# Attention and ternary feed-forward block: the sixth pair's low half on VectorE, folded weights one pair later, powers ahead of a low half, bias in bf16 pieces, high halves first on the queue

## Chip, cores and metric

One core of one Trainium2 chip. The metric is the device time of an execution in microseconds, as the median of several runs. Times inside the kernel come from one profiled execution, counted from the start of its span.

## What is computed

x has 4 sequences of 1024 tokens with 128 channels. Both branches read the layer-normalised xn, and their outputs are added to x:

```
xn = layernorm(x)
Wm = W_attn + (A @ B);  xa = xn @ Wm.T                # 3 x 128 channels
xa = batchnorm(xa) * gamma + beta;  q, k, v = split(xa)
y  = softmax(causal(q @ k.T / sqrt(C))) @ v
y  = y @ W_proj.T @ (W_proj + pA @ pB).T
h  = gelu(xn @ Wq_fc.T);  h = layernorm(h) * ln_w + ln_b     # 512 wide
f  = h @ Wq_pf.T                                      # Wq: signs and zeros by a threshold
out = x + y + f
```

## The kernel before

**Tiles.** 4096 tokens are 32 tiles of 128. The feed-forward branch goes in 16 *pairs* of tiles (k = 0 to 15), attention in 19 *units* (k = 16 to 34) of up to eight 128 x 128 blocks of scores. Pairs and units share buffers and code: each gives a 128 x 1024 array e32 (gelu or exp), which is split into an f16 high half (ScalarE, `g_high` L460 or `exps` L538) and an f16 low half e32 - high (GpSimd, `split_low` L350, L359). SP's queue transposes both halves by DMA (`transposed` L280) into eT. TensorE then multiplies eT by the weights (`ffn_down` L921: high by w_hi and w_lo, low by w_hi) or by the values (`attend_values` L1016). VectorE adds the result, scaled, to x_sb (`ffn_finish` L645 and L651, `finish` L764). The last three units are transposed by TensorE instead.

**Order.** Each engine runs its own list, written out by hand. Most lists follow `STREAM`: pairs 5 to 11, then pairs 12 to 15 alternating with `qu` 0 to 3 (queries and values of four tiles each), then units with `qu` 4 to 7 between them. With step k of the stream the engines also do the "back" part of k - 5 (`AHEAD`): TensorE the products of k - 5, VectorE its finish. A step of a pair on TensorE is `ffn_up(2k, 2k+1)` (L878, L879), then `ffn_down(k - 5)`. Step k of a pair on VectorE is `f_stats(k)` (mean and variance of gelu, L639, L643), then `ffn_finish(k - 5)`. ScalarE does two gelus and the high half.

**Buffers.** e32 and e_split have 4 buffers: gelu of pair k waits for the low half of k - 4, and the low half of k for the transpose of k - 4. eT has 6: the transpose of k waits for the product of k - 6. `ffn_down(m)` waits for `ffn_finish(m - 2)`, whose PSUM bank it takes over.

**The folded weights.** The attention weights depend on batch statistics. The chain is: `norm_sums` (VectorE, L697), the bn chain (GpSimd behind the low half of pair 4, L395 to L404), `scaled_weights` (ScalarE, L507, at k = 8), `folded_weights` (TensorE at the end of k = 8, L970 to L976, which also makes the bias row from ln_b), `weight_maxima` (VectorE at the end of k = 8, L707 to L711), `maxima_across` (TensorE in k = 9, L982), `weight_scales` (VectorE, L717 to L728), `split_weights` (ScalarE at k = 10: m_hi, u_hi_w, four copies of the bias, the column of u_hi), `weights_low` (VectorE at k = 10, L733, L735). `queries(0)` (TensorE behind k = 11, L988) waits for all of it.

**Powers.** `ffn_finish` of four pairs needs f_rs, the inverse deviations, from `inverse_std` (GpSimd, L366 to L368), which comes behind the low halves of pairs 3, 7, 11 and 15.

**SP's queue.** It issues high k, low k, high k + 1, low k + 1 and so on. Each issue waits, in order, for its half and for its eT buffer.

Of the kernel before, what the change touches and what calls it, by code (L numbers as in the profile page):

```python
# [7 lines left out]
ALU = mybir.AluOpType  # L8
# [3 lines left out]
P = 128  # L12
BATCH, T, C, R, H = 4, 1024, 128, 64, 512
TOKENS = BATCH * T
NT = TOKENS // P
GT = 4
# [31 lines left out]
AHEAD = 5  # L48
SUM_COL = 129
# [29 lines left out]
def block_kernel(nc, x_d, w_d, lora_d, out_d):  # L79
    x_v = x_d.rearrange("b (n p) c -> p (b n) c", p=P)  # L80
    out_v = out_d.rearrange("b (n p) c -> p (b n) c", p=P)
    with ExitStack() as ctx:
# [3 lines left out]
        def sem(name):  # L86
# [28 lines left out]
        wq_pf = sb("wq_pf", [P, HC, C], F16)  # L115
        wq_pf32 = sb("wq_pf32", [P, HC, C])
# [4 lines left out]
        ffn_scale = sb("ffn_scale", [P, 2])  # L121
        wm = sb("wm", [P, 3, C])
        wmT = sb("wmT", [P, 3 * C])
        woT = sb("woT", [P, C])
        two_proj = sb("two_proj", [P, C])
# [11 lines left out]
        bias4 = sb("bias4", [P, GT, C])  # L137
# [7 lines left out]
        f_r = sb("f_r", [P, NT])  # L145
# [33 lines left out]
        wm_done, pf32_done = sem("wm_done"), sem("pf32_done")  # L179
# [3 lines left out]
        h_done, gelu_done, fst_done, fmv_done, fr_done, ffin_done = (  # L183
            sem("h_done"), sem("gelu_done"), sem("fst_done"), sem("fmv_done"), sem("fr_done"), sem("ffin_done"))
# [8 lines left out]
            sem("s_done"), sem("nb_done"), sem("ehi_done"), sem("exp_done"), sem("elo_done"))  # L193
        eT_hi_in = [sem(f"eT_hi_in{k}") for k in range(ET_BUFS)]
# [78 lines left out]
        def _(sp):  # L273
# [6 lines left out]
            def transposed(k, part, ready, arrived):  # L280

                wait(sp, used_done, k + 1 - ET_BUFS)
                sp.wait_ge(ready, k + 1)
# [25 lines left out]
        def _(pool):  # L309
# [37 lines left out]
            ln_norm(4)  # L347
            ln_norm(5)
# [13 lines left out]
            def inverse_std(half):  # L362

                at = slice(2 * GT * half, 2 * GT * (half + 1))
                pool.wait_ge(fmv_done, 2 * GT * (half + 1))
                seq.link(nc.gpsimd.tensor_scalar(f_arg[:, at], f_mv[:, at, 1], LN_EPS, None, ALU.add))  # L366
                seq.link(nc.gpsimd.tensor_tensor(f_r[:, at], f_arg[:, at], neg_half[:, 0:2 * GT], ALU.pow))
                nc.gpsimd.tensor_scalar(f_rs[:, at], f_r[:, at], ffn_scale[:, 0:1], None, ALU.mult).then_inc(fr_done, 1)  # L368

            def bias_add(g):  # L370

                pool.wait_ge(ffin_done, GT * (g + 1))
                pool.wait_ge(bias_done, GT + 2)
                nc.gpsimd.tensor_tensor(x_sb[:, bass.ds(GT * g, GT), :], x_sb[:, bass.ds(GT * g, GT), :], bias4[:],
                                        ALU.add).then_inc(badd_done, 1)

            for k in range(NK - 2):
                split_low(k)
# [5 lines left out]
                if k < NF and k % 4 == 3:  # L384
                    inverse_std(k // 4)
# [5 lines left out]
                if k == 4:  # L391
# [13 lines left out]
                    seq.settle()  # L405
                if k == 9:
# [12 lines left out]
        def _(act):  # L419
# [25 lines left out]
            def gelu(n):  # L445
# [3 lines left out]
                if t == 0:  # L449
                    wait(act, elo_done, m + 1 - E_BUFS)  # L450
# [11 lines left out]
            def combined_weights():  # L462

                act.wait_ge(two_mm, 1)
                nc.scalar.activation(wm[:].rearrange("p j c -> p (j c)"), banks[:, 4, 0:3 * C], ACT.Copy).then_inc(wm_done, 1)
                nc.scalar.activation(two_proj[:], banks[:, 4, 3 * C:4 * C], ACT.Copy).then_inc(two_done, 1)
# [43 lines left out]
            def split_weights():  # L510
# [630 lines left out]
```

## Time and profile before

| | us |
|---|---|
| median of 3 runs | 136.61 (136.46 to 136.9) |
| the profiled execution | 136.17 |
| its span | 134.4 |
| busy: TensorE | 122.3 (91%) |
| busy: VectorE, ScalarE, GpSimd | 109.0, 111.0, 108.3 (81 to 83%) |
| transposing DMAs, issue to landing | 64 of them, median 3.4 |

The granted clock of TensorE is full from 20 us on. A DMA issue is shown by the time for which SP is busy with it; its landing comes later. A timeline row gives the start, the time, the engine, line and operation, out<-in, the count, and in brackets the idle time before it with what ended that. A matmul's row ends later than the next one starts, since matmuls are pipelined: the distance between starts is what one costs. The other engines' rows overlap their neighbours a little in the same way.

### The profile page before, as it was taken

To read this page: it belongs to the slowest core of one execution; us is meant where nothing else is said; L and a number is where in the kernel's file an instruction comes from. 1 tells how busy PE (TensorE), PEld (TensorE's weight loads), DVE (VectorE), ACT (ScalarE), POOL (GpSimd) and SP (SyncE) were. 2 spreads that over 40 slices of the span, in tenths; PEclk is the share of its full clock that TensorE was granted. 3 is DMA by queue.
4 is the path that set the end of the run, shared out by engine and by line. 5 is a ranking of instruction groups with operands and counts; after the bars stand their busy time and mean duration, and the time that the engine had idled before them with its cause. 6 is when DMAs were issued, how large, how long until landed. Compare 5 with 4: busy or idle time off the path is not lost.

```text
span 134.4 us, 3844 instructions
## 1 busy us (share of the span) xinstructions
PE 122.3 (91%) x1377; PEld 98.7 (73%) x1377; DVE 109.0 (81%) x370; ACT 111.0 (83%) x182; POOL 108.3 (81%) x104
## 2 busy tenths in 40 slices
PE   5959988899795899999999999999999999998980
PEld 5859766678485677777777877886778868887970
DVE  0798999999694779998996794995995997896870
ACT  4079899989986789999959989999979979999500
POOL 4397649999999999999999999887988989887000
PEclk9977999999999999999999999999999999999999
DMA  4998004199976799999999997999999999999945
GB/s 128 273 306 293 0 0 83 29 172 183 155 139 112 139 130 226 195 140 198 195 105 243 189 174 156 192 128 185 190 129 217 230 156 194 193 142 228 261 123 157
DMA packets 76386, 22.47 MB, mean 167 GB/s; under 512 B 67856, under 2 KB 76048, under 8 KB 76368
## 3 DMA queue, kind: packets, MB, share of 16 engines
q1 hardware_dynamic: 75616, 21.71, 91.1%
q10 hardware_dynamic: 752, 0.52, 1.2%
q8 instruction: 11, 0.18, 0.5%
q14 instruction: 7, 0.06, 0.1%
HBM read 3.35 MB, written 2.10 MB: 41 GB/s over the span
## 4 chain that ended last, share of the span: by engine, by line
PE 61%; POOL 12%; DVE 10%; DMA 5%; issue 5%; ACT 4%; POOLq 0%; ACTq 0%
PE banks L1046 6%; PE banks L1010 5%; PE banks L1012 5%; PE banks L1011 5%; PE banks L1036 5%; PE banks L1037 5%; PE banks L929 4%; PE banks L934 4%; PE banks L930 4%; POOL e_split L359 3%; DMA eT<-e_split 3%; DVE ln_st L612 3%; DMA x_sb<-x_dram 2%; PE banks L878 2%; PE banks L879 2%
## 5 line engine op out<-in xcount | busy, mean ns | idle before, releaser
L359 POOL TENSOR_TENSOR e_split<-e,e_split 128x1024 f16<-128x1024 f32 x33 | 70.0, 2133 | 6.0 <-ACT e L538 5.6
L756 DVE TENSOR_REDUCE nmax<-banks 128x1 f32<-128x1024 f32 (+7 forms) x32 | 22.9, 750 | 7.9 <-PE banks L1013 7.9
L538 ACT ACTIVATE e_split<-banks,nbias,amax 128x1024 f16<-128x1024 f32 (+7 forms) x32 | 25.4, 843 | 4.6 <-DVE nbias L760 4.4
L538 ACT ACTIVATE e<-banks,nbias,amax 128x1024 f32<-128x1024 f32 (+7 forms) x32 | 25.5, 851 | 0.0
L639 DVE BATCH_NORM_STATS2 fst<-e 128x6 f32<-128x512 f32 x32 | 20.4, 680 | 1.8 <-ACT e L452 1.8
L1036 PE MATMUL banks<-u_hi,eT 128*128 128x129 f16 x144 | 19.6, 220 | 0.0
L1037 PE MATMUL banks<-u_lo,eT 128*128 128x128 f16 x144 | 19.6, 219 | 0.0
L452 ACT ACTIVATE e<-banks 128x512 f32<-128x512 f32 x32 | 17.3, 595 | 0.7 <-PE banks L879 0.7
L460 ACT ACTIVATE e_split<-e 128x1024 f16<-128x1024 f32 x16 | 17.0, 1060 | 0.4
L929 PE MATMUL banks<-w_hi,eT 128*128 128x128 f16 x112 | 15.5, 219 | 1.0 <-DVE x_sb L651 1.0
L1010 PE MATMUL banks<-xT_hi,qT_hi 128*128 128x512 f16 (+3 forms) x48 | 15.6, 325 | 0.0
L1011 PE MATMUL banks<-xT_lo,qT_hi 128*128 128x512 f16 (+3 forms) x48 | 15.6, 325 | 0.0
L930 PE MATMUL banks<-w_lo,eT 128*128 128x128 f16 x112 | 15.5, 219 | 0.0
L1012 PE MATMUL banks<-xT_hi,qT_lo 128*128 128x512 f16 (+3 forms) x48 | 15.4, 326 | 0.0
L1036 PEld LDWEIGHTS banks<-u_hi,eT 128*128 128x128 f16 x144 | 14.1, 98 | 0.8
L1037 PEld LDWEIGHTS banks<-u_lo,eT 128*128 128x128 f16 x144 | 14.0, 98 | 0.0
L1046 PE MATMUL banks<-u_hi,eT 128*128 128x129 f16 x144 | 13.4, 220 | 0.4 <-DMA eT<-e_split 0.4
L438 ACT ACTIVATE xn_ring<-x_sb,ln_nb,ln_r 128x128 f32<-128x128 f32 x21 | 9.0, 489 | 5.2 <-POOL ln_nb L331 5.1
L929 PEld LDWEIGHTS banks<-w_hi,eT 128*128 128x128 f16 x112 | 10.9, 98 | 3.0 <-DVE x_sb L651 2.0
L329 POOL TENSOR_TENSOR ln_r<-ln_arg,neg_half 128x4 f32<-128x4 f32 (+1 forms) x6 | 7.3, 1221 | 6.5 <-DVE ln_arg L619 5.1
L878 PE MATMUL banks<-wq_fc,xT_hi 128*128 128x512 f16 x32 | 12.2, 380 | 0.3 <-ACT e L452 0.3
L879 PE MATMUL banks<-wq_fc,xT_lo 128*128 128x512 f16 x32 | 12.1, 379 | 0.0
(169 smaller groups left out, 309.2 us busy)
## 6 DMA issues: line engine op xcount, KB each, us to landing
x_sb<-x_dram SPq DMA_DIRECT2D x4, 256.0 KB, 4.5
x_sb<-x_dram SPq DMA_DIRECT2D x2, 512.0 KB, 6.9
eT<-e_split SPq DMA_TRANSPOSE x64, 3.4
out_dram<-x_sb SPq DMA_DIRECT2D x4, 256.0 KB, 2.7
w_sb<-w_dram SPq DMA_DIRECT2D x1, 775.0 KB, 7.8
out_dram<-x_sb SPq DMA_DIRECT2D x1, 512.0 KB, 3.6
w_sb<-w_dram SPq DMA_DIRECT2D x1, 256.0 KB, 5.2
out_dram<-x_sb ACTq DMA_DIRECT2D x1, 256.0 KB, 3.0
```

Source lines behind the costliest of these rows:

```text
L359: nc.gpsimd.tensor_tensor(e_split[:, buf, 1, 0:width(k)], e32[:, buf, 0:width(k)], e_split[:, buf, 0, 0:width(k)], ALU.subtract).then_inc( ...
L538: last = nc.scalar.activation(to[:, P * first:P * (first + i + 1)], scores_of(a, first, i + 1), ACT.Exp, bias=nbias[:, a % S_BUFS, s:s + 1 ...
L639: nc.vector.bn_stats(fst[:, n, :], e32[:, m % E_BUFS, H * t:H * (t + 1)]).then_inc(fst_done, 1)
L756: seq.mark(nc.vector.tensor_reduce(nmax[:, k % S_BUFS, s:s + 1], scores_of(k, first, i + 1), axis=AXX, op=ALU.max, negate=True))
L929: mm(to, eT[:, buf, 0, HC * t + c, :], w_hi[:, c, :], start=(c == 0), stop=False)
L930: mm(to, eT[:, buf, 0, HC * t + c, :], w_lo[:, c, :], start=False, stop=False)
L1010: mm(to, qT_hi[:, query], xT_hi[:, keys], start=opens, stop=False, skip_group_check=True)
L1011: mm(to, qT_hi[:, query], xT_lo[:, keys], start=False, stop=False, skip_group_check=True)
L1012: mm(to, qT_lo[:, query], xT_hi[:, keys], start=False, stop=hi < end, skip_group_check=True)
L1036: mm(to, eT[:, buf, 0, first + j, :], u_hi[:, n, 0:SUM_COL], start=(j == 0), stop=False)
L1037: mm(to[:, 0:C], eT[:, buf, 0, first + j, :], u_lo[:, n, :], start=False, stop=False)
L1046: last = mm(to, eT[:, buf, 1, first + j, :], u_hi[:, n, 0:SUM_COL], start=False, stop=(j == i))
```

## The change

- The low half of pair 5 is made by VectorE, behind `norm_sums` in step 5. GpSimd leaves it out. Everyone who waits for a low half does so through `wait_low`.
- `norm_sums` moves from ahead of step 5 to the end of it, in front of that low half.
- f_arg, with the scale folded in, is made by VectorE at the end of `f_stats` of pairs 3, 7, 11 and 15. `inverse_std` on GpSimd is the power alone. For pairs 4 to 15 it is moved ahead of the low halves of pairs 6, 10 and 14.
- `scaled_weights`, `folded_weights`, `weight_maxima`, `maxima_across`, `weight_scales` and `split_weights` come one pair later. `maxima_across` is behind `ffn_down` in step 10. On VectorE `weight_maxima` comes ahead of the finish in step 9, and `weight_scales` behind `f_stats` in step 10.
- ln_b is split into three bf16 pieces by four operations on GpSimd, between the last two `ln_norm` blocks. The bias row takes 12 bf16 products instead of 4 in f32, and ScalarE's f32 copy of wq_pf is gone.
- One copy of the bias is kept and broadcast. wm and two_proj are copied in one operation. The column of u_hi moves to GpSimd behind the low half of pair 15.
- SP issues high k + 1 ahead of low k, for all k.

```diff
+LOWS_ON_DVE = [5]
...
+        def wait_low(eng, k):
+
+            if k in LOWS_ON_DVE:
+                eng.wait_ge(elo_dve_done, LOWS_ON_DVE.index(k) + 1)
+            elif k >= 0:
+                eng.wait_ge(elo_done, k + 1 - sum(m < k for m in LOWS_ON_DVE))
...
+            transposed(0, 0, eT_hi_in)
             for k in range(end):
-                if k < end - 2:
-                    transposed(k, 0, ehi_done, eT_hi_in)
-                if k >= end - 3 and k + 1 < end:
-                    transposed(k + 1, 0, ehi_done, eT_hi_in)
-                transposed(k, 1, elo_done, eT_lo_in)
+                if k + 1 < end:
+                    transposed(k + 1, 0, eT_hi_in)
+                transposed(k, 1, eT_lo_in)
...
+            pool.wait_ge(w_in, 16)
+            seq.link(nc.gpsimd.tensor_copy(lnb_part[:, 0, :], lnb_c))
+            seq.link(nc.gpsimd.tensor_tensor(lnb_rest[:], lnb_c, lnb_part[:, 0, :], ALU.subtract))
+            seq.link(nc.gpsimd.tensor_copy(lnb_part[:, 1, :], lnb_rest[:]))
+            nc.gpsimd.tensor_tensor(lnb_part[:, 2, :], lnb_rest[:], lnb_part[:, 1, :], ALU.subtract).then_inc(lnb_done, 1)
             ln_norm(5)
...
-                pool.wait_ge(fmv_done, 2 * GT * (half + 1))
-                seq.link(nc.gpsimd.tensor_scalar(f_arg[:, at], f_mv[:, at, 1], LN_EPS, None, ALU.add))
-                seq.link(nc.gpsimd.tensor_tensor(f_r[:, at], f_arg[:, at], neg_half[:, 0:2 * GT], ALU.pow))
-                nc.gpsimd.tensor_scalar(f_rs[:, at], f_r[:, at], ffn_scale[:, 0:1], None, ALU.mult).then_inc(fr_done, 1)
+                pool.wait_ge(farg_done, half + 1)
+                nc.gpsimd.tensor_tensor(f_rs[:, at], f_arg[:, at], neg_half[:, 0:2 * GT], ALU.pow).then_inc(fr_done, 1)
...
             for k in range(NK - 2):
-                split_low(k)
+                if GT < k < NF and k % GT == 2:
+                    inverse_std(k // GT)
+                if k not in LOWS_ON_DVE:
+                    split_low(k)
...
-                if k < NF and k % 4 == 3:
-                    inverse_std(k // 4)
+                if k == GT - 1:
+                    inverse_std(0)
...
+                if k == NF - 1:
+
+                    pool.wait_ge(m_scale, 1)
+                    nc.gpsimd.tensor_scalar(u_hi[:, :, C:C + 1], xs_col[:].unsqueeze(2), amax[:, 7:8], None, ALU.mult).then_inc(ucol_done, 1)
...
-                for t in range(GT):
-                    nc.scalar.activation(bias4[:, t, :], banks[:, PREP_BANK, 257:257 + C], ACT.Copy).then_inc(bias_done, 1)
-                nc.scalar.activation(u_hi[:, :, C:C + 1], xs_col[:].unsqueeze(2), ACT.Copy, scale=amax[:, 7:8]).then_inc(ucol_done, 1)
+                nc.scalar.activation(bias_row[:], banks[:, PREP_BANK, 257:257 + C], ACT.Copy).then_inc(bias_done, 1)
...
-                    if k == 8:
+                    if k == 9:
                         scaled_weights()
-                    if k == 10:
+                    if k == 11:
                         split_weights()
                     ffn_front(k)
-                    if k == 5:
-                        act.wait_ge(wq_pf_done, 1)
-                        nc.scalar.activation(wq_pf32[:], wq_pf[:], ACT.Copy).then_inc(pf32_done, 1)
...
+                if m % 4 == 3:
+                    at = slice(2 * m - 6, 2 * m + 2)
+                    seq.settle()
+                    dve.wait_ge(fmv_done, 2 * m + 2)
+                    nc.vector.tensor_scalar(f_arg[:, at], f_mv[:, at, 1], LN_EPS, ffn_scale[:, 2:3],
+                                            ALU.add, ALU.mult).then_inc(farg_done, 1)
+
+            def split_low(k):
+
+                buf = k % E_BUFS
+                if k >= E_BUFS:
+                    dve.wait_ge(eT_lo_in[(k - E_BUFS) % ET_BUFS], landed(k - E_BUFS))
+                dve.wait_ge(ehi_done, k + 1)
+                nc.vector.tensor_tensor(e_split[:, buf, 1, 0:width(k)], e32[:, buf, 0:width(k)], e_split[:, buf, 0, 0:width(k)],
+                                        ALU.subtract).then_inc(elo_dve_done, 1)
...
-            norm_sums()
...
-                    if k == 9:
-                        weight_scales()
-                    if k == 10:
+                    if k == 11:
                         weights_low()
                     f_stats(k)
+                    if k == 9:
+                        weight_maxima()
+                    if k == 10:
+                        weight_scales()
                     back(k - AHEAD)
-                    if k == 8:
-                        weight_maxima()
+                    if k == AHEAD:
+                        norm_sums()
+                    if k in LOWS_ON_DVE:
+                        split_low(k)
...
-                for c in range(HC):
-                    last = mm(banks[:, PREP_BANK, 257:257 + C], lnb_c[:, c:c + 1].broadcast_to([P, P]), wq_pf32[:, c, :], start=False, stop=(c == HC - 1))
+                for part in range(3):
+                    for c in range(HC):
+                        last = mm(banks[:, PREP_BANK, 257:257 + C], lnb_part[:, part, c:c + 1].broadcast_to([P, P]), wq_pf[:, c, :],
+                                  start=False, stop=(part == 2 and c == HC - 1))
...
                     ffn_up(2 * k, 2 * k + 1)
-                    if k == 9:
-                        maxima_across()
...
-                    if k == 8:
+                    if k == 9:
                         folded_weights()
+                    if k == 10:
+                        maxima_across()
```

## Rows read from the trace of the kernel before

**Rows 1.** The table of stretches, us from the span's start: busy time and instructions per engine.
```profile
35.88:52.13 16.25, 13.44 (x157) 10.59 (x157) 12.14 (x42) 13.24 (x26) 15.40 (x19) 1.00 0.90 153
46.24:118.50 72.26, 72.26 (x890) 56.69 (x889) 61.33 (x174) 66.44 (x100) 67.07 (x44) 1.00 1.11 180
```

**Rows 2.** The timeline of TensorE, 37 to 52 us.
```profile
37.06 0.23 PE L929 MATMUL banks<-w_hi,eT 128*128 128x128 f16 x1 [1.02 <-DVE x_sb L651]
...
39.27 0.22 PE L929 MATMUL banks<-w_hi,eT 128*128 128x128 f16 x1
...
42.14 0.49 PE L970 MATMUL banks<-ident 128*128 128x128 f32 x2 [1.37 <-ACT wv_scaled L508]
...
43.36 1.06 PE L976 MATMUL banks<-wq_pf,w_sb 128*128 128x128 f32 x8
44.25 0.38 PE L878 MATMUL banks<-wq_fc,xT_hi 128*128 128x512 f16 x1
...
45.70 0.70 PE L982 MATMUL banks<-m_diag,ones 128*128 128x256 f32 x2 [0.42 <-DVE m_diag L711]
...
52.13 0.38 PE L988 MATMUL banks<-xT_hi,m_hi 128*128 128x512 f16 x1
```

**Rows 3.** The timeline of VectorE, 33 to 39 us.
```profile
33.03 0.29 DVE L697 CUSTOM_DVE_ANT_0 bn_prod<-banks,wm 128x128 f32<-128x128 f32 x1
...
33.75 1.28 DVE L639 BATCH_NORM_STATS2 fst<-e 128x6 f32<-128x512 f32 x2
...
36.39 0.61 DVE L651 SCALAR_TENSOR_TENSOR x_sb<-banks,f_rs,x_sb 128x128 f32<-128x128 f32 x2 [1.15 <-POOL f_rs L368]
36.92 1.28 DVE L639 BATCH_NORM_STATS2 fst<-e 128x6 f32<-128x512 f32 x2
...
38.33 0.59 DVE L651 SCALAR_TENSOR_TENSOR x_sb<-banks,f_rs,x_sb 128x128 f32<-128x128 f32 x2
```

**Rows 4.** The timeline of GpSimd, 32 to 38 us.
```profile
32.72 1.17 POOL L383 TENSOR_TENSOR w_lo<-w_centred,w_hi 128x512 f16<-128x512 f32 x1
...
34.20 1.67 POOL L367 TENSOR_TENSOR f_r<-f_arg,neg_half 128x8 f32<-128x8 f32 x1
...
36.24 2.14 POOL L359 TENSOR_TENSOR e_split<-e,e_split 128x1024 f16<-128x1024 f32 x1
```

**Rows 5.** The timeline of ScalarE, 41 to 49 us.
```profile
41.39 0.40 ACT L507 ACTIVATE wq_scaled<-wm,bn 128x128 f32<-128x128 f32 x1 [1.56 <-POOL bn L404]
...
47.60 0.37 ACT L513 ACTIVATE m_hi<-banks,amax 128x128 f16<-128x128 f32 x1 [0.54 <-DVE amax L723]
...
48.12 0.78 ACT L516 ACTIVATE bias<-banks 128x128 f32<-128x128 f32 x4
```

**Rows 6.** The timeline of VectorE, 44 to 51 us.
```profile
44.53 0.28 DVE L707 TENSOR_REDUCE amax<-banks 128x1 f32<-128x129 f32 x1
...
46.44 0.43 DVE L717 TENSOR_REDUCE amax<-banks 128x2 f32<-128x256 f32 x1 [0.79 <-PE banks L982]
...
50.64 0.34 DVE L733 SCALAR_TENSOR_TENSOR m_lo<-banks,amax,m_hi 128x128 f16<-128x128 f32 x1
```

**Rows 7.** The timeline of VectorE, 123.7 to 125.1 us.
```profile
123.77 0.71 DVE L782 TENSOR_TENSOR e_last<-e,e_split 128x512 f16<-128x512 f32 x1
...
124.41 0.68 DVE L782 TENSOR_TENSOR e_last<-e,e_split 128x512 f16<-128x512 f32 x1
```

**Rows 8.** The timeline of SP's queue: the low half of pair 5, and the last twelve issues.
```profile
43.47 1.23 SPq L284 DMA_TRANSPOSE eT<-e_split  x1
...
106.42 17.73 SPq L284 DMA_TRANSPOSE eT<-e_split  x12
```

**Rows 9.** The timeline of GpSimd, 111 to 117 us.
```profile
111.58 4.32 POOL L359 TENSOR_TENSOR e_split<-e,e_split 128x1024 f16<-128x1024 f32 x2 [0.25 <-ACT e L538]
```

**Rows 10.** The chain that ended last, 118 to 124 us.
```profile
118.51 4.07 DMA eT<-e_split
```

**Rows 11.** The timeline of TensorE, 121 to 124 us.
```profile
122.62 0.64 PE L1046 MATMUL banks<-u_hi,eT 128*128 128x129 f16 x8 [0.44 <-DMA eT<-e_split]
```

More of the change, by code:

```diff
@@ L114, in block_kernel @@
         wq_fc = sb("wq_fc", [P, H], F16)
-        wq_pf = sb("wq_pf", [P, HC, C], F16)
-        wq_pf32 = sb("wq_pf32", [P, HC, C])
+        wq_pf = sb("wq_pf", [P, HC, C], BF16)
+        lnb_part = sb("lnb_part", [P, 3, HC], BF16)
+        lnb_rest = sb("lnb_rest", [P, HC])
         lnw_abs = sb("lnw_abs", [P, 2])
@@ L120, in block_kernel @@
         lnw_s = sb("lnw_s", [P, HC])
-        ffn_scale = sb("ffn_scale", [P, 2])
-        wm = sb("wm", [P, 3, C])
+        ffn_scale = sb("ffn_scale", [P, 3])
+        combined = sb("combined", [P, 4, C])
+        wm, two_proj = combined[:, 0:3, :], combined[:, 3, :]
         wmT = sb("wmT", [P, 3 * C])
         woT = sb("woT", [P, C])
-        two_proj = sb("two_proj", [P, C])
         gram = sb("gram", [P, C + 1])
@@ L136, in block_kernel @@
         u_lo_w = sb("u_lo_w", [P, C], F16)
-        bias4 = sb("bias4", [P, GT, C])
+        bias_row = sb("bias_row", [P, C])
         w_ln = sb("w_ln", [P, HC, C])
@@ L144, in block_kernel @@
         f_arg = sb("f_arg", [P, NT])
-        f_r = sb("f_r", [P, NT])
         f_rs = sb("f_rs", [P, NT])
@@ L278, in _, with transposed @@
             sp.dma_start(w_sb[:, W_PF:], w_d[:, W_PF:]).then_inc(w_in, 16)
-            def transposed(k, part, ready, arrived):
+            def transposed(k, part, arrived):
                 wait(sp, used_done, k + 1 - ET_BUFS)
-                sp.wait_ge(ready, k + 1)
+                if part == 0:
+                    sp.wait_ge(ehi_done, k + 1)
+                else:
+                    wait_low(sp, k)
                 sp.dma_start(eT[:, k % ET_BUFS, part, 0:width(k) // P, :], e_split[:, k % E_BUFS, part, 0:width(k)],
@@ L449, in gelu @@
                 if t == 0:
-                    wait(act, elo_done, m + 1 - E_BUFS)
+                    wait_low(act, m - E_BUFS)
                     wait(act, fst_done, 2 * (m + 1 - E_BUFS))
@@ L464, in combined_weights @@
                 act.wait_ge(two_mm, 1)
-                nc.scalar.activation(wm[:].rearrange("p j c -> p (j c)"), banks[:, 4, 0:3 * C], ACT.Copy).then_inc(wm_done, 1)
-                nc.scalar.activation(two_proj[:], banks[:, 4, 3 * C:4 * C], ACT.Copy).then_inc(two_done, 1)
+                nc.scalar.activation(combined[:].rearrange("p j c -> p (j c)"), banks[:, 4, :], ACT.Copy).then_inc(two_done, 1)
             ln_norm(0)
@@ L972, in folded_weights @@
                 mm(banks[:, PREP_BANK, C:C + 1], wm[:, 1, :], bn[:, 10, 0:1], start=True, stop=True)
[L973 to L976 removed]
+                mm(banks[:, PREP_BANK, C + 1:2 * C + 1], wv_scaled[:], two_proj, start=True, stop=True)
+                mm(banks[:, PREP_BANK, 257:257 + C], bn[:, 8, 2:3].broadcast_to([P, P]), two_proj, start=True, stop=False)
+                for part in range(3):
+                    for c in range(HC):
+                        last = mm(banks[:, PREP_BANK, 257:257 + C], lnb_part[:, part, c:c + 1].broadcast_to([P, P]), wq_pf[:, c, :],
+                                  start=False, stop=(part == 2 and c == HC - 1))
                 last.then_inc(m_mm, 1)
```

30 lines of the change are left out of this document (16 added, 14 removed).

## The prediction, made before the changed kernel was run

> **What bounds the kernel now.** I first read the table of stretches, with busy time per engine. From 46.24 to 118.50 us TensorE is busy for all 72.26 us, at full clock [rows 1]: there the kernel is its matmuls, and an edit elsewhere gains only if it lets this stretch begin earlier or end otherwise. From 35.88 to 52.13 it is busy for 13.44 of 16.25 us: 2.8 us are lost just ahead of the full stretch [rows 1]. I then read TensorE's timeline for what ended each gap [rows 2]: 1.02 us before 37.06 (the down products of pair 2 wait for VectorE's finish of pair 0), 1.37 us before 42.14 (the folded weights wait for ScalarE's scaled weights), 0.42 us before 45.70 (the maxima wait for VectorE). Each goes back one engine: the finish of pair 0 sat 1.15 us idle until GpSimd's f_rs [rows 3], and ScalarE sat idle 1.56 us until GpSimd's bn chain [rows 5]. So GpSimd's order bounds this stage; its own timeline shows it with split, w_lo, powers and split end to end [rows 4].
>
> The last view is the chain that ended last. It holds TensorE until 118.4, then one transposing DMA of 4.07 us from 118.51 [rows 10], whose landing TensorE waits for (0.44 us idle) [rows 11]. It is the low half of pair or unit 29. GpSimd had written that half by 111.58 + 4.32 = 115.90 [rows 9]; it stood 2.6 us in SP's queue, which issues 12 transposes in 17.73 us, 1.48 us each [rows 8]. Queue and TensorE are thus nearly tied at the end.
>
> **The powers and the start of the down products.** Now GpSimd does f_arg, f_r, f_rs; after the change only the power, with f_arg on VectorE, ready beforehand (f_stats of pair 3 is over before w_lo). w_lo ends at 32.72 + 1.17 = 33.89 and the power takes 1.67 [rows 4]: 35.56 instead of f_rs's end near 36.24. VectorE starts 0.11 later, 35.67 instead of 36.39, and TensorE 0.67 after that [rows 2, 3]: pair 2's down products start at 36.34 instead of 37.06. A gain of 0.72 us so far.
>
> **What VectorE gets for it.** norm_sums moves behind that finish (33.03 to 33.75, 0.72 us [rows 3]) and the low half of pair 5 follows. The nearest row for the latter is e_last, the same subtraction over half the columns: 0.68 us, the next starting 0.64 later [rows 7]. Less about 0.1 of fixed cost that a pair of such halves would pay twice, I take 1.13 us for 1024 columns (ends: 1.1, and GpSimd's 2.14 for the same size [rows 4]). Then f_stats of pair 6 (36.92 to 38.33, 1.41 us), the finish of pair 1 (0.51 to the next instruction, 0.67 to TensorE) [rows 2, 3]. In sum: 35.67 + 0.51 + 0.72 + 1.13 + 1.41 = 39.44, and TensorE can start pair 3's down products at 40.11. It would be ready at 36.34 + 2.21 (one down and one up product, 37.06 to 39.27 [rows 2]) = 38.55. So **a new gap of 1.56 us** opens on TensorE; the step that was 39.27 is 40.11. The low half on VectorE, meant to relieve GpSimd, lies on the path here. For pair 4 VectorE needs 39.44 + 0.51 + 1.41 + 0.2 (the new f_arg, an estimate from neighbours of 0.15 to 0.26) + 0.67 = 42.23, TensorE is ready at 42.32: no gap.
>
> **Folded weights.** They now follow pair 4's down products: 42.32 + 1.35 = 43.67. GpSimd's split of pair 4 starts at 35.6 instead of 36.24 and the bn chain follows it as before, so ScalarE's scaled weights come near 40.8 + 0.7 [rows 4, 5]: long before. The gap of 1.37 is gone. The block took 2.11 us (42.14 to 44.25) [rows 2]; four f32 products with lnb took 0.89 of it (43.36 to 44.25, eight records); twelve in bf16 at the 0.055 us of f16 ones of that size take 0.66: 1.88 us, until 45.55. ScalarE also drops the 0.52 us copy of wq_pf, one copy of two_proj, three of bias4 and the u_hi column; only those ahead of the new chain below count.
>
> **The chain to the queries.** VectorE takes the maxima 0.28 after TensorE's last lnb product (44.25 to 44.53): 45.83; done after 1.09, 46.92 [rows 2, 6]. Then it must finish pair 4 (0.51) and take f_stats of pair 10 (1.41), both now ahead of weight_scales: 48.84. TensorE has the maxima across by then (45.55 + 2.21 + 0.54 = 48.30). From weight_scales to ScalarE's m_hi 1.16 us (46.44 to 47.60): 50.00. m_hi and u_hi_w 0.52 and one bias copy 0.30 [rows 5]: 50.82, against six copies before. weights_low takes 0.60 (50.64, 0.26 between starts, 0.34) [rows 6]: 51.5, and TensorE starts the queries at **51.55, before 52.13** [rows 2]. It would be ready at 48.30 + 2.21 = 50.51, so a second gap of about 1.0 us. The stage gives **0.58 us**. As a check, between starts: saved are 0.72, then 1.53 (42.14 less the natural start 39.27 + 1.34; the row's 1.37 counts from the modelled end), 0.59 (45.70 less 44.25 + 0.86) and the 0.23 of bf16, 3.1 in all; given back are 1.56 and 1.04.
>
> **What must follow for 0.58 us to reach the end.** From 52 us on TensorE is full and the other engines wait for it, so the shift carries, if transposes keep up. GpSimd: with pair 5 off it (2.14 us) and two small operations less per power, it now stands at the power ahead of pair 6 until VectorE's f_arg of pair 7, 39.44 + 0.51 + 1.41 + 0.2 = 41.56. Queued behind that wait are lows 6, 7, 8 and so their DMAs and, one buffer round later, ScalarE's gelus. Low 6 is written at 41.6 + 1.67 + 2.14 = 45.4; its transpose lands some 3.4 us later (the page's median), at 48.8. TensorE wants it 1.3 us behind the start of up product 11, 48.30 + 1.3 = 49.6: a margin of 0.8, the thinnest I find. Lows 7 to 9 follow at 2.14 each. The same wait before pairs 10 and 14 comes when GpSimd has the time that pair 5 left it. ucol (one small operation, 0.3 us as f_rs was) moves onto GpSimd behind low 15, whose product is five units away: nothing. The four lnb pieces (four small operations, about 1.1 us with their waits) fall where GpSimd waits for VectorE's ln_arg of the last block; were that cover gone, the last xn_ring tiles would be up to 1.1 us late.
> The queue: pair 5's low half, issued at 43.47 when GpSimd had it [rows 8], is ready near 38.1 and goes out near 41, and each high half goes one place earlier. Now the queue no longer stands at a low half while a high half is ready. Price: low k waits for the high half of k+1 too, and stands one issue later when both are ready, 1.48 us at most. A low is used five units, over 10 us, behind its pair's up product, so this is hidden wherever the margin isn't as thin as pair 6's. At the end low 29 has 2.6 us of queue ahead of it, and goes out some 1.5 us earlier, and the 0.44 us gap [rows 11] closes. In sum 0.58 + 0.44 = **1.0 us**.
>
> The row for e_last that ran 0.17 us beside a GpSimd subtraction took 0.71, the one with GpSimd idle 0.68 [rows 7]. So a little is lost beside GpSimd; over 0.8 us of overlap with its low 4 that is 0.2 at most, inside the range. The Trainium skill, page "GPSIMD Engine Reference", section "Key points", says that GpSimd shares its SBUF interfaces with VectorE and contends with VectorE instructions that have two SBUF inputs, which the new low half is. The two rows agree in sign; how far it goes for a long overlap no run here shows. By that rule in its hardest form the third rival would come true.
>
> **Rivals.**
> (a) *VectorE does not hold TensorE up.* If down products of pair 3 and the queries need not wait for it, both new gaps vanish: 0.58 + 1.56 + 1.04 + 0.44 = 3.6 us, 132.6 in the profile's terms. Against it: VectorE's steps are serial by its program order, and their lengths come from rows. A part of it (a gap of 0.5 less) is likelier.
> (b) *The queue is the bound.* It issues nearly back to back from 43.47 to the end. If low 29 is no earlier in spite of the new order, TensorE gets earlier and waits longer at 122.6: 0 to 0.4 us gained, no change. For it: of the 1.48 us between issues, issuing takes 1.23 and more [rows 8], so little of it is waiting. Against: the queue had stood at low 5 until 43.47, and now it has passed that low 2 us sooner.
> (c) *Slower: VectorE's low half collides with GpSimd's.* Place: 36.90, beside low 4 which runs to 37.7. Price: it waits 0.8 us for it and then runs at GpSimd's 2.14 instead of 1.13: 1.8 us. All of it lies on the path to 40.11 and from there to the queries. It decides from 1.0 us, where the whole gain is gone; at 1.8 the kernel is 0.8 us slower, 137.0 in the profile's terms.
> (d) *The order does not bite*, that is, all is hidden and nothing moves by more than 0.4 us.
>
> **The numbers.** The profiled execution took 136.17 us (span 134.4 and 1.8 around it), 0.44 below the median of three, 136.61. 136.17 - 1.0 = 135.17; as a median **135.6 us**. Chances: forecast (0.4 to 1.6 us gained) 0.50; (a), whole or in part, 0.15; (b) and (d) 0.20; (c) 0.15. About 0.3% (0.4 us) is what a measurement of this kernel can tell from no change. Faster by more than that 0.64, within 0.19, slower 0.17. The range reaches into (a) by half its price and to the end of (c) less its last part: 134.1 to 137.0.
>
> **What would show it.** Right: TensorE's down products of pair 2 near 36.3, a gap of 1 to 2 us before pair 3's that VectorE's finish ends, no gap before the folded weights, a gap of about 1 us before the queries ended by weights_low, these at 51.3 to 51.8, then TensorE full to the end and no wait for a DMA near 121. Wrong: VectorE's low half longer than 1.4 us; TensorE waiting for a transpose between 49 and 118; queries later than 52.1; more than 0.5 us of idle before TensorE's last products.

## The result, and the profile after

The changed kernel took **138.66 us** (median of six runs, 137.74 to 139.79) beside 136.54 for the kernel before: a ratio of 1.0164, 95% interval 1.0129 to 1.0198. It is slower. Measured again later, on the chip of e8 to e10 (r0 below), it was 137.86 against 136.76, ratio 1.0080 (1.0037 to 1.0123). The forecast was 135.6, range 134.1 to 137.0: wrong in its sign. Some executions of any kernel are disturbed and over 1.5% longer than its fastest: ratios leave them out, medians do not, and since the profiled executions of e2, e3, e7, e8 and r0 were such ones, only the mechanism is read from these.

The profiled execution took 138.54 us. Its page begins:

```profile
span 136.7 us, 3853 instructions
## 1 busy us (share of the span) xinstructions
PE 122.5 (90%) x1381; PEld 98.6 (72%) x1381; DVE 114.1 (83%) x376; ACT 110.2 (81%) x176; POOL 105.8 (77%) x100
...
L382 POOL TENSOR_TENSOR f_rs<-f_arg,neg_half 128x8 f32<-128x8 f32 x4 | 6.6, 1640 | 6.6 <-DVE f_arg L665 6.6
```

The span grew by 2.3 us over 134.4, and GpSimd idles 6.6 us in front of three of its powers, for VectorE's f_arg. TensorE's timeline, its gaps from 36 us to the end, answers to [rows 2, 11]:

```profile
36.37 0.23 PE L964 MATMUL banks<-w_hi,eT 128*128 128x128 f16 x1 [0.21 <-DVE x_sb L683]
...
40.74 0.23 PE L964 MATMUL banks<-w_hi,eT 128*128 128x128 f16 x1 [1.68 <-DVE x_sb L683]
...
44.35 0.44 PE L1006 MATMUL banks<-ident 128*128 128x128 f32 x2
...
48.40 0.65 PE L1020 MATMUL banks<-m_diag,ones 128*128 128x256 f32 x2
...
53.67 0.39 PE L1026 MATMUL banks<-xT_hi,m_hi 128*128 128x512 f16 x1 [2.18 <-DVE u_lo_w L767]
...
122.50 0.46 PE L1084 MATMUL banks<-u_hi,eT 128*128 128x129 f16 x5 [1.16 <-DMA eT<-e_split]
```

Pair 2's down products start at 36.37 (forecast 36.34), the folded weights at 44.35 and the maxima at 48.40 without a gap. But pair 3's down products come at 40.74, 0.63 later than forecast, and the queries at 53.67: 2.12 later than forecast and 1.54 later than before (52.13). At the end TensorE waits 1.16 us for a transpose instead of 0.44. 1.54 + 0.72 = 2.26 us, and that is the growth of the span.

Both stages lead to VectorE. Its timeline from 31 to 54 us:

```profile
31.79 1.12 DVE L665 TENSOR_SCALAR f_arg<-f_mv,ffn_scale 128x8 f32<-128x8 f32 x1
...
36.93 1.84 DVE L674 TENSOR_TENSOR e_split<-e,e_split 128x1024 f16<-128x1024 f32 x1
...
40.09 0.59 DVE L683 SCALAR_TENSOR_TENSOR x_sb<-banks,f_rs,x_sb 128x128 f32<-128x128 f32 x2
...
42.20 0.23 DVE L665 TENSOR_SCALAR f_arg<-f_mv,ffn_scale 128x8 f32<-128x8 f32 x1
...
50.50 2.08 DVE L760 TENSOR_TENSOR amax<-m_bias,amax 128x1 f32<-128x1 f32 x1
52.50 0.60 DVE L683 SCALAR_TENSOR_TENSOR x_sb<-banks,f_rs,x_sb 128x128 f32<-128x128 f32 x2
53.02 0.34 DVE L765 SCALAR_TENSOR_TENSOR m_lo<-banks,amax,m_hi 128x128 f16<-128x128 f32 x1
```

And GpSimd's from 30 to 71 us:

```profile
30.75 2.13 POOL L375 TENSOR_TENSOR e_split<-e,e_split 128x1024 f16<-128x1024 f32 x1 [0.26 <-ACT e_split L482]
...
35.55 2.13 POOL L375 TENSOR_TENSOR e_split<-e,e_split 128x1024 f16<-128x1024 f32 x1
37.64 1.18 POOL L413 TENSOR_TENSOR bn<-bn 128x3 f32<-128x3 f32 x1
...
44.17 8.39 POOL L375 TENSOR_TENSOR e_split<-e,e_split 128x1024 f16<-128x1024 f32 x4
...
55.45 1.65 POOL L382 TENSOR_TENSOR f_rs<-f_arg,neg_half 128x8 f32<-128x8 f32 x1 [2.14 <-DVE f_arg L665]
```

The line to see is the one of **2.08 us at 50.50: a product of two numbers per partition**, the last operation of weight_scales. In the kernel before the same operation took 0.20; VectorE's timeline there, at 47.6 us:

```profile
47.60 0.20 DVE L728 TENSOR_TENSOR amax<-m_bias,amax 128x1 f32<-128x1 f32 x1
```

In the changed kernel GpSimd runs its low halves 6 to 9 without a break from 44.17 to 52.56. The last of them starts at 50.44, 0.06 us ahead of the small product, and the product ends at 52.58, with it. Behind it in VectorE's order stand the finish of pair 5 (52.50) and weights_low (53.02, 53.28), for which the queries wait. The same pattern stands at three other places. VectorE's new low half starts at 36.93 and ends at 38.77; low 4 ends at 37.68, so it ran for 1.1 us and was held for 0.75 before that. f_arg took 1.12 at 31.79 and ended at 32.91, with GpSimd's low 3 (32.88), against 0.23 at 42.20, where GpSimd idles. And the other way round: GpSimd's operation on 128x3 at 37.64 took 1.18, until VectorE's low half ended; its neighbour of the same kind at 38.90 took 0.19. So an instruction of one engine here waits, *while it counts as busy*, for the end of the other's.

The second loss is in the tail. The chain that ended last, from 112 to 123 us:

```profile
113.13 2.10 POOL e_split L375
115.23 0.09 issue
115.32 2.14 POOL e_split L375
...
117.51 4.94 DMA eT<-e_split
...
122.50 0.46 PE banks L1084 x5
```

And the timeline of SP's queue at that place:

```profile
116.14 1.27 SPq L296 DMA_TRANSPOSE eT<-e_split  x1
...
117.51 1.29 SPq L296 DMA_TRANSPOSE eT<-e_split  x1
```

Counted back from the last of the issues, those at 116.14 and 117.51 are the high half of unit 29 and the low half of unit 28, and the five and three products of 122.50 and 123.14 are unit 28's. (The chain names the subtraction that ended at 117.46, which is low 29; that is a coincidence of 0.05 us, for low 28 had been written by 115.26 and the queue was at the high half of 29 until 117.41.) In the kernel before TensorE waited for low 29 instead. Is it the new order that holds low 28 up, or was all of GpSimd's work late? The experiments bear on that, though they do not settle it.

### The profile page after: what moved, and what is told of

It is laid out like the page before. It is cut to its first block, busy times and chain, and to the rows that moved or that the text cites. A ratio compares the mean times of both kernels' runs of the same rounds, so it can differ in the third digit from the quotient of the medians.

```text
span 136.7 us, 3853 instructions
## 1 busy us (share of the span) xinstructions
PE 122.5 (90%) x1381; PEld 98.6 (72%) x1381; DVE 114.1 (83%) x376; ACT 110.2 (81%) x176; POOL 105.8 (77%) x100
## 4 chain that ended last, share of the span: by engine, by line
PE 53%; DVE 27%; DMA 6%; POOL 4%; issue 4%; ACT 3%; ACTq 0%; DVEq 0%; SPq 0%; POOLq 0%
DVE fst L656 7%; PE banks L1084 4%; PE banks L1048 4%; PE banks L1050 4%; PE banks L1049 4%; PE banks L964 4%; DMA eT<-e_split 4%; PE banks L1074 4%; PE banks L965 4%; PE banks L969 4%; PE banks L1075 4%; POOL e_split L375 3%; PE banks L884 3%; DMA x_sb<-x_dram 2%; DVE xT_lo L605 2%
## 5 line engine op out<-in xcount | busy, mean ns | idle before, releaser
L375 POOL TENSOR_TENSOR e_split<-e,e_split 128x1024 f16<-128x1024 f32 x32 | 67.9, 2135 | 4.8 <-ACT e L557 4.5
L382 POOL TENSOR_TENSOR f_rs<-f_arg,neg_half 128x8 f32<-128x8 f32 x4 | 6.6, 1640 | 6.6 <-DVE f_arg L665 6.6
```

The lines of the kernel that those rows point to most:

```text
L375: nc.gpsimd.tensor_tensor(e_split[:, buf, 1, 0:width(k)], e32[:, buf, 0:width(k)], e_split[:, buf, 0, 0:width(k)], ALU.subtract).then_inc( ...
```

## The experiments

**Theory A**: the two-input product of weight_scales, caught by GpSimd's low halves, is the loss. **Rival B**: VectorE's low half for pair 5 is. **Rival C**: the queue's new order is. **Rival D**: the powers moved ahead of the lows are (they leave GpSimd waiting for f_arg). The letters are those of this list; the expectations, as recorded, give theirs to other rivals.

**e1: the same product with one tensor input** (A).

```diff
-nc.vector.tensor_tensor(amax[:, 9:10], m_bias[:], amax[:, 6:7], ALU.mult)
+nc.vector.tensor_scalar(amax[:, 9:10], m_bias[:], amax[:, 6:7], None, ALU.mult)
```

> The changed kernel, with one line altered: the last small operation of weight_scales (m_bias times amax, 128x1) takes amax as a per-partition scalar instead of as a second tensor, so it has one tensor input from SBUF. Theory A (a VectorE instruction with two SBUF inputs waits until the GpSimd subtraction that is running is over): the operation falls from 2.08 us to about 0.15 to 0.2, weights_low then waits for the bias (near 51.3), the queries start near 51.9 instead of 53.67, and the time falls by 1.5 to 1.8 us, to about 137.0 as a median. Rival B (the 2.08 us is a wait for a semaphore or for ScalarE, shown as the instruction's own time): it stays near 2 us, the queries near 53.7, the time unchanged. Rival C (the end is set by the transposing queue whatever the queries do): the operation is short, the queries early, and TensorE waits longer for a transpose at the end; less than 0.5 us gained.

Measured: **136.38 us** (ten runs), ratio to the kernel before 0.9979 (0.9942 to 1.0016), span 134.7. VectorE's timeline of e1 at 51 us:

```profile
50.88 0.21 DVE L760 TENSOR_SCALAR amax<-m_bias,amax 128x1 f32<-128x1 f32 x1
51.01 0.60 DVE L683 SCALAR_TENSOR_TENSOR x_sb<-banks,f_rs,x_sb 128x128 f32<-128x128 f32 x2
```

And TensorE's timeline of e1, its gaps:

```profile
41.12 0.23 PE L964 MATMUL banks<-w_hi,eT 128*128 128x128 f16 x1 [1.62 <-DVE x_sb L683]
...
52.38 0.39 PE L1026 MATMUL banks<-xT_hi,m_hi 128*128 128x512 f16 x1 [0.59 <-DVE u_lo_w L767]
...
122.93 0.64 PE L1084 MATMUL banks<-u_hi,eT 128*128 128x129 f16 x8 [0.50 <-DMA eT<-e_split]
```

GpSimd's low 9 stands beside it as before (50.82 to 52.95), and it takes 0.21. So the 2.08 was no wait for a semaphore either, since e1 leaves all of these as they were. The queries start 1.29 earlier (although this execution was 0.37 later already at 36.74), and the wait at the end falls from 1.16 to 0.50. Between the medians lie 138.66 - 136.38 = 2.3 us, between the two profiled executions 138.54 - 136.57 = 2.0, and 1.5 if the changed kernel's second measurement (137.86) is taken; the two kernels were not measured beside each other. By its ratio e1 can't be told from the kernel before: changing one instruction takes the whole loss away, the larger wait of the tail included. A way from the stall to the tail is f_arg, which stands behind it in VectorE's order: GpSimd idles 0.49 us before the next power instead of 2.14. That this is the way is not shown, and e2 speaks against it as the only one.

**e2: pair 5's low half back on GpSimd** (B).

```diff
-LOWS_ON_DVE = [5]
+LOWS_ON_DVE = []
```

> The changed kernel with pair 5's low half back on GpSimd. Theory A: VectorE no longer spends 1.84 us on it; the finish of pair 1 comes 1.8 us earlier (near 38.4 instead of 40.1), TensorE's gap before pair 3's down products (1.68) is gone, and GpSimd's bn chain starts without the 1.18 us first operation. GpSimd's later lows come 2.1 us later. The queries start 1 to 2 us earlier if the small two-input operation isn't caught again by a low half, and about as before if it is. Time 136.5 to 138. Rival (taking the low half off GpSimd is worth more than it costs VectorE): the queries later than 53.67 and the time above 139.

Measured: 137.72 us (ten runs), ratio 1.0025 (0.9978 to 1.0072). The finish of pair 1 comes at 38.62 instead of 40.09, but the gap moves: TensorE waits 1.94 us at 48.17 for pair 5's low transpose, and the product is caught again. VectorE's timeline of e2:

```profile
50.92 2.13 DVE L760 TENSOR_TENSOR amax<-m_bias,amax 128x1 f32<-128x1 f32 x1
```

The queries start at 54.15, no earlier than in the changed kernel. But TensorE has no wait over 0.1 us for a transpose at the end, although GpSimd idles 2.14 us before the same power as there. By its ratio this kernel can't be told from the one before, though its median lies 1.1 us above. So B is not what makes the queries late, but it has a part in the tail: in these profiles the growth of the wait there is gone both when the stall is taken away (e1) and when VectorE's low half is (e2).

**e3: the queue's order of the kernel before, in the changed kernel** (C).

```diff
-transposed(0, 0, eT_hi_in)
 for k in range(end):
-    if k + 1 < end:
+    if k < end - 2:
+        transposed(k, 0, eT_hi_in)
+    if k >= end - 3 and k + 1 < end:
         transposed(k + 1, 0, eT_hi_in)
```

> The changed kernel with SP's order of before: high k, low k, high k + 1, but for the last ones. Theory A: the queries stay at 53.7 or so; at the end the low half of unit 28 is issued one place earlier, TensorE's wait of 1.16 us there shrinks by 1 us or moves to unit 29 as before (0.4 us). 0.5 to 1.0 us gained. Rival (high halves first pays): 0.3 us or more lost, with more idle of the queue in 42 to 75 us.

Measured: 139.9 us (four runs), ratio 1.0206 (1.0128 to 1.0284). I had expected a gain of 0.5 to 1.0 us, and there is none: TensorE waits 0.60 and then 1.28 us for transposes at 125.55 and 127.89. The order is not the cause; C falls.

**e8: high halves first alone, in the kernel before.** The counterpart, in a kernel without the stall.

```diff
+transposed(0, 0, ehi_done, eT_hi_in)
 for k in range(end):
-    if k < end - 2:
-        transposed(k, 0, ehi_done, eT_hi_in)
-    if k >= end - 3 and k + 1 < end:
+    if k + 1 < end:
         transposed(k + 1, 0, ehi_done, eT_hi_in)
```

> The kernel before, with only SP's order changed: high k + 1 ahead of low k, for all k. Theory A (the queue gains nothing while GpSimd's lows come on time, and a low half stands one issue later at the end): the wait for the low half of unit 28 or 29 stays between 0.4 and 1.2 us; the time within 0.5 us of before. Rival (high first is worth 1 us or more by itself, as the changed kernel with the old order, 1 to 2 us slower than the changed one, would suggest): 135.5 or less.

Measured: 136.09 us (ten runs), ratio 0.9958 (0.9921 to 0.9995); the wait near the end is 0.33 against 0.44. A small gain: the step of the queue is sound. That it would close the gap of 0.44 was too much.

**e4: the powers back behind lows 7, 11 and 15** (D).

```diff
 for k in range(NK - 2):
-    if GT < k < NF and k % GT == 2:
-        inverse_std(k // GT)
...
-    if k == GT - 1:
-        inverse_std(0)
+    if k < NF and k % 4 == 3:
+        inverse_std(k // 4)
```

> The changed kernel with the powers of pairs 4 to 15 back behind the low halves of pairs 7, 11 and 15. Theory A: GpSimd's idle of 6.6 us on f_arg is gone, lows 6, 10 and 14 are 2 to 4 us earlier, and the queue keeps a lead, so that the last transposes are issued 1 us or more earlier; but the small two-input operation still meets a low half, so the queries stay near 53.7. 0.5 to 1.2 us gained at the end. Rival: VectorE then waits for f_rs at pairs 4, 8 and 12 as in the kernel before (0.6 to 1.2 us each), and nothing is gained or up to 1 us lost.

Measured: 139.19 us (four runs), ratio 1.0170 (1.0116 to 1.0224). VectorE's timeline of e4:

```profile
42.48 1.56 DVE L663 TENSOR_SCALAR f_arg<-f_mv,ffn_scale 128x8 f32<-128x8 f32 x1
...
52.12 0.28 DVE L758 TENSOR_TENSOR amax<-m_bias,amax 128x1 f32<-128x1 f32 x1
```

TensorE's timeline of e4:

```profile
44.62 0.23 PE L962 MATMUL banks<-w_hi,eT 128*128 128x128 f16 x1 [1.21 <-DVE x_sb L681]
...
53.62 0.39 PE L1024 MATMUL banks<-xT_hi,m_hi 128*128 128x512 f16 x1 [0.74 <-DVE u_lo_w L765]
```

The product escapes (0.28), yet nothing is won: now f_arg is caught (1.56 instead of 0.23) and TensorE stands 1.21 us more before pair 4's down products; the queries come at 53.62 all the same. Later f_args are held as well, 2.17 at 55.12 and 1.24 at 70.08. So moving the powers back gains nothing; but e4 exchanges one hold for others, and does not price D by itself. A warning comes with it: where the stalls fall is a matter of phase between two engines, and any reordering deals them anew.

**p1: the stall by itself.** Nine unused VectorE instructions in the kernel before, of several forms, most where GpSimd is usually in a long operation.

```diff
+nc.vector.tensor_tensor(probe[:, 0:1], w_sb[:, 0:1], w_sb[:, 8:9], ALU.mult)
+nc.vector.tensor_scalar(probe[:, 8:16], w_sb[:, 0:8], 2.0, None, ALU.mult)
+nc.vector.tensor_scalar(probe[:, 32:33], w_sb[:, 0:1], w_sb[:, 8:9], None, ALU.mult)
+nc.vector.tensor_scalar(probe[:, 40:44], w_sb[:, 0:4], 2.0, None, ALU.mult)
...
```

> The kernel before with nine small VectorE instructions added, which write a tile that nobody reads; the output is unchanged. Behind f_stats of pairs 12 to 15: a product of two 128x1 tensors in SBUF (beside GpSimd's low 11), the same beside GpSimd's power, a 128x8 tensor by a constant (beside low 13 or so), a 128x1 tensor by a constant. Behind the row maxima of units 2, 3, 5, 6, 9: 128x2 by a constant, 128x1 by a per-partition scalar, 128x4 by a constant, a product of two 128x512 tensors, 128x512 by a constant. Theory A (VectorE instructions that use a second read from SBUF wait for the end of GpSimd's running subtraction): both-tensor forms beside a low half last until its end, 0.3 to 2.1 us for the 128x1 one, up to 2.7 for 128x512; beside the power, which hardly reads SBUF, 0.15 to 0.2; 128x1 by a constant or a scalar 0.15 to 0.2 wherever it falls; 128x8 by a constant as long as the low half still runs. Rival B (only a shared rate, no exclusion): every small one 0.15 to 0.3, the 128x512 product 0.7 to 1.4 whatever GpSimd does.

VectorE's timeline of p1, six of the nine:

```profile
58.00 1.37 DVE L812 TENSOR_TENSOR probe<-w_sb 128x1 f32<-128x1 f32 x1
...
62.48 1.39 DVE L814 TENSOR_TENSOR probe<-w_sb 128x1 f32<-128x1 f32 x1
...
66.96 1.09 DVE L816 TENSOR_SCALAR probe<-w_sb 128x8 f32<-128x8 f32 x1
...
82.29 0.20 DVE L827 TENSOR_SCALAR probe<-w_sb 128x1 f32<-128x1 f32 x1
...
88.45 1.72 DVE L829 TENSOR_SCALAR probe<-w_sb 128x4 f32<-128x4 f32 x1
...
103.66 1.77 DVE L833 TENSOR_SCALAR probe<-w_sb 128x512 f32<-128x512 f32 x1
```

GpSimd's timeline of p1, what ran beside them:

```profile
55.12 4.24 POOL L360 TENSOR_TENSOR e_split<-e,e_split 128x1024 f16<-128x1024 f32 x2
...
61.71 4.22 POOL L360 TENSOR_TENSOR e_split<-e,e_split 128x1024 f16<-128x1024 f32 x2
...
82.29 2.14 POOL L360 TENSOR_TENSOR e_split<-e,e_split 128x1024 f16<-128x1024 f32 x1
...
88.02 2.13 POOL L360 TENSOR_TENSOR e_split<-e,e_split 128x1024 f16<-128x1024 f32 x1 [0.27 <-ACT e L539]
```

The first ends at 59.37, GpSimd's low at 59.36; the second at 63.87, the first of its two lows (2.14) at 63.85; the one of 128x4 at 90.17, the low at 90.15. The price is not a rate but the rest of GpSimd's instruction. Held are the products of two tensors in SBUF even with one column, and the f32 products by a constant with 4, 8 and 512 columns. **Not held** is the one-column product by a per-partition scalar: 0.20 from 82.29, beside a low that starts in the same moment. That is the form that e1 uses, and there and in e9 the low had started before it, by 0.06 and by 0.95 us (0.21 each). Of the other three probes one fell where GpSimd idles (one column by a constant, 0.12), one ended with GpSimd's operation after 0.27 (two columns by a constant), and the product of two 128x512 tensors took 1.07 us from 93.36, 0.54 beyond the end of GpSimd's low. The probe made for the power fell beside a low, so the power's case was left to the next runs. (The kernel with the probes took 142.49 in its one run.)

**e5: the edits of e1 and e2 together.**

> The changed kernel with the one-input form of the last operation of weight_scales, and pair 5's low half back on GpSimd. Against the run with the one-input form alone it tells what VectorE's low half is worth by itself. Theory A: VectorE's 1.84 us and the 1.6 us gap before pair 3 go, but low 5 is ready only at 43.1 and TensorE waits 1.9 us for its transpose at pair 5: the queries at 52.0 to 52.6, the same as with the low half on VectorE, time 136.0 to 136.8. Rival (it pays on VectorE): over 137.

Measured: 136.76 us (ten runs), ratio 1.0014 (0.9977 to 1.0051). TensorE waits 1.94 us at 48.11 for pair 5's low transpose. The queries start at 53.38, 1.0 later than e1's, but the wait at the end is gone, as in e2. Against e1's 136.38 there is no gain: taking that half off GpSimd is worth something, putting it where it stands costs as much.

**e6 and e7: low 4 on VectorE instead of low 5, beside GpSimd's small operations** (with e1's product). e6 puts it ahead of the finish of pair 0, and norm_sums back ahead of step 5; e7 also moves the bn chain behind low 5.

```diff
-LOWS_ON_DVE = [5]
+LOWS_ON_DVE = [4]
...
+                    if k - 1 in LOWS_ON_DVE:
+                        split_low(k - 1)
                     back(k - AHEAD)
-                    if k == AHEAD:
-                        norm_sums()
-                    if k in LOWS_ON_DVE:
-                        split_low(k)
```

> The one-input form, and instead of pair 5's the low half of pair 4 on VectorE, in front of the finish of pair 0, while GpSimd computes its power (which should not exclude it); norm_sums at its old place. The bn chain on GpSimd then runs ahead of low 5. Theory A: VectorE's low half takes 1.1 us, not 1.84, most of it in time in which VectorE waited for f_rs; pair 3's down products start near 39.5 to 40 instead of 41.1, the queries 1 us earlier than with the one-input form alone, time 135.2 to 135.9. Rival: its low half is caught by GpSimd all the same (1.8 us or more) or low 5 becomes late; 136.4 or more.

Measured: 136.87 us (ten runs), ratio 1.0012 (0.9968 to 1.0057). VectorE's low half of e6 took 1.20 from 36.84, not held. GpSimd's timeline of e6:

```profile
36.92 1.86 POOL L416 TENSOR_TENSOR bn<-bn,neg_half 128x3 f32<-128x3 f32 x1
```

It was held in its turn: 1.86 instead of the 0.88 that this power takes in the changed kernel. TensorE then waits 2.00 us at 38.62, because the low half lies ahead of finish 0, and the gain hoped for is not there.

> As the run with low 4 on VectorE, but GpSimd takes low 5 ahead of the bn chain. Theory A: low 5's transpose is 3 us earlier, TensorE never waits for it, the bn chain ends 2.1 us later, near 39.7, still ahead of the scaled weights' place; but low 5 on GpSimd now starts beside VectorE's low 4, so one of them lasts up to 1 us longer. 135.0 to 135.9. Rival: the bn chain is late and the folded weights wait: 136 or more.

Measured: 139.02 us (ten runs), ratio 1.0063 (1.0016 to 1.0110), slower and not faster as expected. VectorE's timeline of e7:

```profile
37.21 2.39 DVE L674 TENSOR_TENSOR e_split<-e,e_split 128x1024 f16<-128x1024 f32 x1
```

GpSimd's low 5 (36.38 to 38.51) held it for 1.3 us, and the gap became 3.19. The same instruction costs 1.20 in e6 and 2.39 in e7; only what GpSimd does beside it differs.

**e9: low 5 two steps later, beside GpSimd's power** (with e1's product).

```diff
                     back(k - AHEAD)
                     if k == AHEAD:
                         norm_sums()
-                    if k in LOWS_ON_DVE:
-                        split_low(k)
+                    if k - 2 in LOWS_ON_DVE:
+                        split_low(k - 2)
```

> The one-input form, and pair 5's low half on VectorE moved from behind norm_sums to behind the finish of pair 2, where GpSimd computes the power of pairs 4 to 7. Theory A: it lasts 1.1 to 1.3 us instead of 1.84; the finish of pair 1 comes 1.8 us earlier, the gap of 1.6 us before pair 3's down products goes, GpSimd's first bn operation lasts 0.2 instead of 1.18. The weights' chain on VectorE is then what holds the queries: these near 51.0 to 51.8 instead of 52.4, time 135.3 to 136.0. Rival (the step is paid anyway, only later): queries at 52.2 or more and a time as with the one-input form alone, 136.4.

Measured: **135.15 us** (ten runs), ratio **0.9912** (0.9873 to 0.9952), span 133.0: ahead of both kernels. VectorE's timeline of e9:

```profile
41.15 1.21 DVE L674 TENSOR_TENSOR e_split<-e,e_split 128x1024 f16<-128x1024 f32 x1
```

GpSimd's timeline of e9:

```profile
37.64 0.21 POOL L413 TENSOR_TENSOR bn<-bn 128x3 f32<-128x3 f32 x1
...
40.87 1.64 POOL L382 TENSOR_TENSOR f_rs<-f_arg,neg_half 128x8 f32<-128x8 f32 x1 [0.17 <-DVE f_arg L665]
```

TensorE's timeline of e9, its gaps from 38 us to 130:

```profile
46.94 0.40 PE L969 MATMUL banks<-w_hi,eT 128*128 128x128 f16 x4 [0.93 <-DMA eT<-e_split]
...
51.18 0.39 PE L1026 MATMUL banks<-xT_hi,m_hi 128*128 128x512 f16 x1 [0.16 <-DVE u_lo_w L767]
```

The low half took 1.21 wholly within the power's 1.64: this power, under way, does not hold VectorE. The gap before pair 3 is gone and so is the wait at the end; the price is 0.93 for pair 5's low transpose. The queries start at 51.18, 0.95 before [rows 2]'s 52.13; with the 0.44 of [rows 11] that is 1.39, and the span fell by 1.4.

**e10: e9 with weight_scales ahead of the statistics of pair 10.**

```diff
+                    if k == 10:
+                        weight_scales()
                     f_stats(k)
                     if k == 9:
                         weight_maxima()
-                    if k == 10:
-                        weight_scales()
```

> As the last, and weight_scales ahead of f_stats of pair 10 instead of behind it. Theory A: the chain from the maxima to the queries loses up to 1.4 us of statistics; the queries start when TensorE is ready for them, near 50.2 to 50.8, time 134.3 to 135.5, better than both kernels. Rival C (the transposing queue sets the end): the queries are early but the wait for a transpose near 122 grows by as much, and the time stays at 136.

Measured: 136.69 us (ten runs), ratio 0.9990 (0.9956 to 1.0024). A miss. VectorE's timeline of e10:

```profile
48.58 0.42 DVE L749 TENSOR_REDUCE amax<-banks 128x2 f32<-128x256 f32 x1 [1.29 <-PE banks L1020]
```

TensorE's maxima are not there before 48.58, as in e9 (48.55): VectorE idled 1.29 us and had the 1.4 us of statistics still to do, ahead of weights_low. The queries came at 52.45.

**r0: the changed kernel again**, on e9's chip.

> The changed kernel unaltered, as the reference for the other three of this call, on their chip. All theories: 138.0 to 139.2 us, its 128x1 two-input product near 50.5 lasting about 2 us again, since the low half of GpSimd that it meets follows from the same order of work.

Measured: 137.86 us (twelve runs), as told above; the product took 2.08 there too.

## Why the prediction was wrong, step by step

- **The failed step is "From weight_scales to ScalarE's m_hi 1.16 us ... weights_low takes 0.60 ... 51.5".** The steps of that chain were costed by their durations of before, and the last operation of weight_scales was put at nothing: it was 0.20 us in a place where GpSimd was just ending its low halves. The change moves it to 50.50, into four of them in a row. It took 2.08 and stands ahead of finish 5 and weights_low: the queries came at 53.67 and not at 51.55. But for the low half, in rival (c), the forecast moved VectorE's and GpSimd's work each on its own clock and never laid the new timelines beside each other. e1 shows that without this one hold the loss against the kernel before is gone.
- **The term "1.13 us for 1024 columns" was mis-sized: 1.84.** Its bare duration was right (1.1 after the wait; 1.20 and 1.21 in e6 and e9). Missed was the hold of 0.75. The row of e_last (0.71, with 0.17 beside GpSimd [rows 7]) was read as "little is lost"; but an overlap of 0.17 us can show very little. A held low half runs 1.09 us behind its release, beside 1.20 when it is not held, so a full hold would have added about 0.06 us here (an estimate from these durations), and 0.03 was seen: too little to tell the two apart. The range of this cost ought to have gone by a full hold. The 0.71 us too much are what made pair 3's down products 0.63 later than forecast.
- **Rival (c) named the engines and the first place, not its size.** The wait for low 4 came (0.75 of its 0.8); the second half, that VectorE then runs at GpSimd's 2.14, did not. By its price the kernel would have been at 137.0 in the profile's terms; it was at 138.54, mostly because the same mechanism struck a second time where it was not looked for.
- **"Low 29 goes out 1.5 us earlier, and the 0.44 us gap closes"** failed: TensorE waited 1.16 us at unit 28, and low 29 went out at 120.27 instead of 118.51. Between 40 and 75 us the queue waited 5.8 us in all for low halves. Without the stall (e1) these are 4.2 us and the wait at the end is 0.50, for unit 29 as before: the growth is gone, but the gap hasn't closed. In e9 it has; in e2 and e5, where GpSimd makes low 5, it has too, with later queries.
- **Right**: the start at 36.37 (forecast 36.34); that GpSimd's shorter power gives 0.7 us there; no gap before the folded weights; the lnb pieces cost nothing (GpSimd's idle time hid them); pair 6's transpose in time. With e1's edit of one instruction the gap before the queries is 0.59 (forecast 1.0), and they start at 52.38 in an execution 0.37 late: about 0.5 later than the forecast, which is nearly the mis-sized low half. (The check by starts comes to 3.1 - 2.6 = 0.5 us and not 0.58; nothing hangs on it.)
- **The Trainium skill**, page "SBUF — State Buffer", sections "SBUF: two separate sides" and "Who interferes with whom", puts it as a lock: VectorE and GpSimd share one pair of ports, and whichever instruction begins first keeps it for its whole length, against VectorE instructions with two SBUF inputs or in a two-port mode. The ends of p1's probes (59.37 and 59.36, 63.87 and 63.85) agree, and so does GpSimd's 1.18 at 37.64. I had read only the short form of the rule, on contention, and gave its hard form 0.15. One row departs: GpSimd's power reads SBUF too, but did not hold VectorE's two-input low half in e9; there the measurement decides.

What stays open: why e3 is slower still than the changed kernel, where its profile shows two waits for transposes; and how the wait of the tail comes about, which in these profiles grew only with the stall and VectorE's low half together. Nor was it tried why a power under way lets VectorE pass, whereas it waits itself (e6).

## What to carry to other kernels

When a change moves work of VectorE or GpSimd, lay the two new timelines over each other and look for each VectorE instruction with two SBUF inputs (or an f32 one with a constant or a per-partition scalar over several columns, as f_arg) that now falls beside a long GpSimd subtraction: its price is the rest of that instruction, however small it is itself. On the path, give a product of one column one tensor input and a per-partition scalar, or put the instruction beside GpSimd's power. A single odd duration (2.08 where 0.20 stood) in a timeline that shows no idle time can be a wait in disguise, and is worth the first experiment.

## What the runs showed of the hardware that I had not expected

- A 128x1 f32 product can take 2.08 us (2.13 in e2): two inputs in SBUF, beside 128x1024 subtractions of GpSimd at 2.13 each. With one tensor input and a per-partition scalar: 0.21 (e1), 0.20 (p1).
- The hold works both ways: GpSimd's 128x3 operation 1.18 against 0.21 (changed kernel, e9), its power of 128x3 1.86 against 0.88 (e6, changed kernel).
- A product by a constant in f32 is held as well: 1.09 with 8 columns, 1.72 with 4, 1.77 with 512. So is f_arg, which adds a constant and multiplies by a per-partition scalar over 8 columns: 1.12 and 1.56 against 0.23.
- A two-input subtraction of 128x1024 ran in 1.21 us inside a power of GpSimd that took its usual 1.64.
